# The hand-over from attention to the output projection: reciprocals, normalisation and value products of the last two heads in another order

## What was changed

The reciprocals of head 15 and their widening are made by VectorE, behind its last transpose, and no longer by GpSimd. GpSimd's loop over heads is one pass shorter, that pass is written out behind it without the reciprocals of head 15, and so `normalise(H - 2)` follows `normalise(H - 3)` directly. TensorE does the second half of head 15's value products directly behind the main output projection, with `spread_recip(H - 1)` behind block 8 of its 16 blocks, and `direct(H - 2)` comes after both.

```diff
@@ semaphores
+        last_recip_ready = sem("last_recip_ready")
+        last_wide_ready = sem("last_wide_ready")
@@ GpSimd
-            with pool.Fori(0, (H - 4) // 2) as it:
+            with pool.Fori(0, (H - 6) // 2) as it:
                 for k in range(2):
                     pool.wait_ge(av_ready, it * 2 + (3 + k))
                     spread_v(it * 2 + (4 + k), k)
                     normalise(it * 2 + (2 + k), k, it + 1)
                     widen_recip(it * 2 + (4 + k))
+            for k in range(2):
+                pool.wait_ge(av_ready, H - 3 + k)
+                spread_v(H - 2 + k, k)
+                normalise(H - 4 + k, k, H // 2 - 2)
+                if k == 0:
+                    widen_recip(H - 2)
             normalise(H - 2, 0, H // 2 - 1)
@@ VectorE
             turn(H - 1, 1, NP - 1)
 
+            dve.wait_ge(recip_wide_ready, H - 1)
+            dve.wait_ge(av_ready, H - 1)
+            nc.vector.reciprocal(recip, rowsum[:, (H - 1) * NQ:H * NQ]).then_inc(last_recip_ready, 1)
+            dve.wait_ge(last_recip_ready, 1)
+            nc.vector.tensor_tensor(recip_wide.rearrange("p (q i) -> p q i", q=NQ),
+                                    rep_ap(recip, [(1, NQ), (0, NI)]), rep_ap(spread_mask, [(0, NQ), (1, NI)]),
+                                    ALU.mult).then_inc(last_wide_ready, 1)
             dve.wait_ge(last_recip_out, 1)
@@ TensorE, spread_recip
-                pe.wait_ge(recip_wide_ready, h + 1)
+                if isinstance(h, int) and h == H - 1:
+                    pe.wait_ge(last_wide_ready, 1)
+                else:
+                    pe.wait_ge(recip_wide_ready, h + 1)
@@ TensorE, behind the main output projection
+            for kb in range(KB):
+                values(H - 1, 1, kb, NQ // 2, NQ)
+                if kb == KB // 2:
+                    spread_recip(H - 1, ps[0][:, 0:128]).then_inc(last_recip_mm, 1)
             pe.wait_ge(wo_blocks_in, 16)
             pe.wait_ge(o_norm, H - 1)
             for b in range(B):
                 direct(H - 2, b)
-            spread_recip(H - 1, ps[0][:, 0:128]).then_inc(last_recip_mm, 1)
-            for kb in range(KB):
-                values(H - 1, 1, kb, NQ // 2, NQ)
             pe.wait_ge(o_norm_last, 1)
             for b in range(B):
                 direct(H - 1, b).then_inc(wo_mm, 1)
```

## What the kernel has to compute

```python
score = (content_score + pos_score) / jnp.sqrt(jnp.float32(P))
weights = jax.nn.softmax(score, axis=-1)
out = jnp.einsum('bhst,bhtp->bhsp', weights, val)
out = out.transpose(0, 2, 1, 3).reshape(B, S, D)
return out @ Wo + bo
...
x = x + 0.5 * _L0_ffn_ref(_layernorm(x, axis=-1), ...)
x = x + _L0_attn_ref(_layernorm(x, axis=-1), ...)
x = x + 0.5 * _L0_ffn_ref(_layernorm(x, axis=-1), ...)
```

## Baseline

| what | before |
|---|---|
| median of 3 runs (lowest to highest) | 437.73 us (437.1 to 438.21) |
| the profiled execution: its own time, its span | 437.5 us, 435.7 us |
| VectorE busy | 391.7 us (90% of the span) |
| TensorE matmuls busy | 352.1 us (81%) |
| ScalarE busy | 264.1 us (61%) |
| GpSimd busy | 179.6 us (41%) |

### Profiler output for the unedited kernel

How to read it: one execution, slowest core, us unless ns; L and a number is a source line. 1 busy time by engine, 2 the same in 40 slices (tenths; PEclk the granted TensorE clock), 3 DMA queues, 4 the chain that set the end, 5 groups by cost and what they waited for, 6 DMA issues and landing times.

```text
span 435.7 us, 18133 instructions
## 1 busy us (share of the span) xinstructions
PE 352.1 (81%) x7344; PEld 289.2 (66%) x7344; DVE 391.7 (90%) x563; ACT 264.1 (61%) x642; POOL 179.6 (41%) x218
## 2 busy tenths in 40 slices
PE   1887798685979889798897988978889788964993
PEld 1665665563868668686686866867768677931683
DVE  8879888359999999999999999999999999919595
ACT  1687364336666666666666666666666666703990
POOL 7445747448322505325053250532505325024562
PEclk9999899989999999999999999999999999986798
DMA  7005257574121322213222132131322440200002
GB/s 218 1 2 173 70 157 225 134 206 111 37 79 26 87 66 46 77 26 82 63 41 78 21 86 64 39 79 27 80 63 39 85 75 14 68 3 2 0 26 72
DMA packets 58853, 31.01 MB, mean 71 GB/s; under 512 B 35470, under 2 KB 57454, under 8 KB 58702
## 3 DMA queue, kind: packets, MB, share of 16 engines
q1 hardware_dynamic: 57470, 29.18, 26.0%
q0 software_dynamic: 672, 0.49, 0.7%
q10 hardware_dynamic: 672, 0.80, 0.6%
HBM read 19.44 MB, written 10.88 MB: 70 GB/s over the span
## 4 chain that ended last, share of the span: by engine, by line
DVE 57%; issue 20%; PE 9%; ACT 5%; POOL 4%; DMA 2%; SPq 1%; DVEq 1%; POOLq 0%; ACTq 0%
DVE pT L981 28%; DVE negmax L967 20%; PE pair L1082 2%; DVE xh L788 2%; PE pair L1040 1%; ACT v_rep L671 1%; DVE sqsum L900 1%; ACT v_rep L683 1%; DVE x L914 1%; DMA qs_scratch<-pT 1%; POOL grs L519 1%; DVE stat L778 1%; DVE pT L948 1%; ACT pT L653 1%; PE pair L1063 1%
## 5 line engine op out<-in xcount | busy, mean ns | idle before, releaser
L719 ACT ACTIVATE probs<-pair,negmax 128x512 f32<-128x512 f32 x256 | 173.9, 684 | 103.6 <-DVE negmax L967 103.6
L981 DVE STREAM_TRANSPOSE pT<-probs 128x1024 f32<-128x1024 f32 x128 | 156.8, 1225 | 0.4 <-ACT probs L719 0.4
L967 DVE TENSOR_REDUCE negmax<-pair 128x2 f32<-128x1024 f32 x128 | 151.8, 1186 | 5.4 <-PE pair L1201 5.4
L1184 PE MATMUL pair<-stage_k,stage_c 128*32 128x512 f16 x1024 | 114.4, 395 | 33.9 <-ACT probs L719 30.9
L582 POOL TENSOR_TENSOR xh<-rowsum,xh 128x16 f32<-128x16 f32 x16 | 46.5, 2904 | 172.9 <-ACT probs L719 172.9
L1190 PE MATMUL pair<-stage_z,stage_q 128*32 128x512 f16 x1024 | 111.2, 381 | 0.0
L1201 PE MATMUL pair<-stage_z,stage_q 128*32 128x446 f16 (+58 forms) x1024 | 101.5, 280 | 0.0
L1196 PE MATMUL pair<-stage_z,stage_q 128*32 128x488 f16 (+55 forms) x1024 | 98.2, 275 | 0.0
L1225 PE MATMUL pair<-pT,v_diag 128*32 128x128 f32 (+1 forms) x2176 | 91.0, 270 | 0.0
L1184 PEld LDWEIGHTS pair<-stage_k,stage_c 128*32 128x32 f16 x1024 | 51.2, 140 | 47.7 <-ACT probs L719 37.3
L1225 PEld LDWEIGHTS pair<-pT,v_diag 128*32 128x32 f32 x2176 | 70.1, 113 | 2.0 <-issue 0.2
(11 more groups left out here) (116 smaller groups left out, 368.0 us busy)
## 6 DMA issues: line engine op xcount, KB each, us to landing
stage_z<-z_scratch SPq DMA_DIRECT2D x16, 254.0 KB
stage_q<-qs_scratch SPq DMA_DIRECT2D x116, 24.0 KB
qs_scratch<-pT SPq DMA_DIRECT2D x9, 256.0 KB, 2.6
stage_z<-z_scratch SPq DMA_DIRECT2D x16, 128.0 KB
kc_scratch<-pT SPq DMA_DIRECT2D x8, 256.0 KB, 4.1
stage_z<-z_scratch SPq DMA_DIRECT2D x16, 127.5 KB
stage_c<-qc_scratch SPq DMA_DIRECT2D x61, 32.0 KB
stage_k<-kc_scratch SPq DMA_DIRECT2D x15, 128.0 KB
```

Source lines behind the costliest of these rows:

```text
L719: nc.scalar.activation(probs[:, q % 6, :], score_pair(q // 2)[:, q % 2, :], ACT.Exp, bias=negmax[:, q % 8:q % 8 + 1], accum_out=rowsum[:, ...
L967: nc.vector.tensor_reduce(negmax[:, 2 * n % 8:2 * n % 8 + 2], score_pair(n)[:, :, :], AX.X, ALU.max, negate=True).then_inc(max_ready, 1)
L981: nc.vector.transpose(pT[:, par, 2 * n:2 * n + 2, :].rearrange("p a s -> p (a s)"), probs[:, 2 * n % 6:2 * n % 6 + 2, :].rearrange("p a s ...
L1184: mm(bank[32 * j:32 * j + 32, :], all_rows[:, 32 * j:32 * j + 32], stage_k[:, par, :], start=True, stop=False, skip_group_check=True)
```

## A guess before measuring

With GpSimd out of the chain, TensorE work bounds the stretch: from 381.60 us it ends at 387.87 at old durations (gain 3.08 us) or 386.37 at full clock (4.6). Taking 4.1 gave 433.6 us, range 432.5 to 435.3.

## On the chip

| what | before | after |
|---|---|---|
| median, 4 runs each (lowest to highest) | 437.42 us (436.67 to 438.21) | 432.33 us (432.15 to 432.43) |
| profiled execution: its own time, its span | 437.5 us, 435.7 us | 432.4 us, 430.6 us |

A forecast was written before the change was run, and what follows sets the result against it.

The forecast's parts named there:

- GpSimd's queue holds TensorE up: Before direct(14): normalise(14) queues behind GpSimd's 2.90 us power without needing it; TensorE idles from 381.60 to 384.22 us.
- VectorE's two small operations cost no more than 0.30 us each and hide behind nine of the sixteen blocks of head 15's value products: Before the spread product: both operations end near 382.1 us, while TensorE is still in value products started at 381.60.
- VectorE's last product hides behind direct(14): Ahead of direct(15): VectorE's 0.30 us product runs under direct(14) and drops out of the chain.
- without the gap the clock stays full: Value products after the main projection: full clock instead of mean 0.67, so 1.92 us instead of 2.87; spread product 0.49.
- I take 4.1 us of gain, as part of the clock may be lost: Whole kernel: gain set at 4.1 us, below the full-clock 4.6, giving 433.6 us.
- The sum at full clock: Main projection to direct(15): full-clock TensorE work ends at 386.37 us, a gain of 4.6 us.
- both directs: Output projection of heads 14 and 15: 1.18 us for each direct at full clock.
- the feed-forward shifts as a whole: Behind direct(15): the feed-forward moves earlier as one piece, keeping its own idle stretches.
- the strongest way to lose the gain: Feed-forward: half clock lasts some 5 us of work longer, time about 438.0 us; same 0.04, slower 0.03.
- half-clock sum: Main projection to direct(15): at old durations 381.60 + 2.87 + 0.73 + 1.49 + 1.18 = 387.87, a gain of 3.08 us.

## Review

### Why the prediction was right in its mechanism and too cautious in its size

**The main cause.** TensorE no longer stands idle for GpSimd between the main output projection and the sum with x, and its clock no longer falls behind that idle gap. The stage took 9.35 us before and 4.45 after. The 4.90 us are 2.62 us of idle time ahead of `direct(14)`, which adds head 14 to the output projection, 0.46 us of waiting for VectorE's last product, which normalises head 15, and 1.82 us less for the same TensorE work (6.27 us before: 1.49, 0.73, 2.87 and 1.18; 4.45 after: 1.14, 0.42, 0.92 and 1.97). By the parts of the change, added one on the other, 3.22 us come with the place of head 14's normalisation in GpSimd's queue, 1.02 with the reciprocals on VectorE and 0.66 with TensorE's order.

**Step: GpSimd's queue holds TensorE up.** Right. The normalisation of head 14 needs nothing of head 15's reciprocals, but stood behind their 2.90 us power. With only these two swapped in the kernel before, the stage took 6.13 us, so that 3.22 of the 4.90 us were gained. That GpSimd works its queue strictly in order is also what the Trainium skill says (PSUM — Partial Sum Buffer, section Engine vs sequencer instructions); the traces agree: `normalise(14)` starts at 383.62 when queued behind the reciprocals, though its input is ready at 376.46, and at 376.51 in the kernel after. The chain of waits of the kernel before, with the power, the normalisation and, on TensorE, the spread product:

```profile
380.28 2.90 POOL xh L582
...
383.62 0.47 POOL o_sb L594
...
385.71 0.73 PE pair L1212 x2
```

**Step: VectorE's two small operations cost no more than 0.30 us each and hide behind nine of the sixteen blocks of head 15's value products.** Right: 0.21 and 0.29 us, ready 0.9 us early. They are worth having: with the reciprocals on GpSimd, but behind `normalise(14)`, TensorE waited 0.88 us and the stage took 5.39 us, 0.94 more. The Trainium skill (GPSIMD Engine Reference, section 4.1 Engine selection) gives GpSimd as about 2 times slower than VectorE on an elementwise operation with two inputs. Here the 128x128 product took 0.41 us on GpSimd and 0.29 on VectorE, 1.4 times. The reciprocals of 128x16 took 2.90 us as a power on GpSimd and 0.21 as VectorE's own reciprocal, 14 times, but that is a power against a reciprocal, two different operations.

**Step: VectorE's last product hides behind direct(14).** Right: with TensorE's old order in the changed kernel the product is no longer hidden, TensorE waits 0.47 us for it, and the stage takes 5.11 us, 0.66 more than after. The order of TensorE is therefore a small part of the gain.

**Step: without the gap the clock stays full.** Right, and shown apart from the other parts of the change. The kernel before, with 2.40 us of unused products in the gap, kept its order and what it waits for; the granted clock was 1.00 and not 0.50, and the stage 1.57 us shorter. Of the 1.82 us less TensorE work this is 1.56 (6.27 to 4.71 us). The remaining 0.26 are the two directs in a row, 1.97 us together against 2.32 apart, less 0.09 that the value products take longer in two pieces (2.06 against 1.97). The clock was read in one execution of each kernel; that it falls in every execution of the kernel before isn't shown, but by the ratio of the whole times filling the gap gained between 0.35 and 2.14 us.

**Step that was mis-sized: "I take 4.1 us of gain, as part of the clock may be lost".** No part of it was lost. The sum at full clock, 4.6 us, followed from the rows, and the 0.5 us taken off had no row behind it. With it the prediction came to 433.6 us with a lower end of 432.5, and the time was 432.33, 0.17 below. The kernel before itself now had a median 0.31 us below the one that the prediction counted from, so the gain says more than that margin: 5.1 us against 4.1. Of the 1.0 us between them 0.5 is what was taken off, 0.3 is TensorE's work, and 0.2 came behind the sum with x. The terms of that work: value products 2.06 us (1.92 forecast), spread product 0.42 (0.49), both directs 1.97 (2.36), 4.45 in all (4.77). The mis-sized term is the directs. 1.18 us is the row of one group by itself; in the timeline one group took 1.14 us, behind a wait as well as directly behind the main projection, and two in a row 2.00. Why two in a row take less than twice one, no run shows.

**Step: the feed-forward shifts as a whole.** Right: 44.75 us from the sum with x to the end before, 44.58 after. The clock, which was named as the strongest way to lose the gain, did fall in the layer norm behind the sum, as it had before, but it cost no more than before. The half clock that began there lasted 13.7 us before, 10.2 after, and 6.8 in the kernel with head 15's reciprocals back on GpSimd, which took 44.57 us from the sum to the end. So how long it lasted hardly shows in this stretch. Of the 0.17 us, 0.16 lie between the sum and the first product of the feed-forward (8.79 us before, 8.63 after); their cause was not found.

### What to carry to other kernels

Where a slow engine with an in-order queue sits at a hand-over, look at what stands queued behind its long operation without needing it: moving that one piece ahead gave 3.2 of 4.9 us, before any work changed engines. Price an idle gap of TensorE with the work behind it, too: the granted clock there says how much of that work ran at half speed. Here that cost 1.6 us behind a gap of 2.6, and nothing behind gaps of 0.9. And where rows give both a full-clock and a half-clock sum, look at what each needs to hold, and forecast one of them rather than a figure between the two.

### What the runs showed of the hardware that was not expected

At the hand-over the clock fell after the gap, not in it. In the kernel before TensorE was idle from 381.60 to 384.22 us at a granted clock of 1.00, and the clock went to 0.50 at about 384.9, when TensorE had been busy again for some 0.7 us; it was back at 1.00 at about 388.3, under the value products. Idle gaps of 0.88 and 0.95 us in two of the experiments left it at 1.00.

The place of the fall is not fixed, though. In the layer norm behind the sum with x TensorE was idle for 3.9 us in each of these kernels. In the kernel after, the clock stayed at 1.00 through that gap and 1.1 us of work, and fell at about 391.4. With TensorE's old order put back it fell at about 388.1, inside the gap, 1.9 us after TensorE had stopped:

```profile
386.40:389.30 2.90, 0.00 (x0) 0.00 (x0) 2.83 (x13) 0.00 (x0) 0.86 (x2) 0.80 0.01 3
```

So the stretch with the low clock is to be looked for in an idle gap and behind it, and a busy engine in a row of the profile doesn't mean that its clock was full.
